# Feature buffer laid out by example and then step; a lot's tokens transposed straight from it

**Profile.** How to read it: one execution, slowest core, us unless ns; L and a number is a source line. 1 busy time by engine, 2 the same in 40 slices (tenths; PEclk the granted TensorE clock), 3 DMA queues, 4 the chain that set the end, 5 groups by cost and what they waited for, 6 DMA issues and landing times.

```text
span 1781.6 us, 36065 instructions
## 1 busy us (share of the span) xinstructions
PE 1694.0 (95%) x14807; PEld 1438.8 (81%) x14807; DVE 1196.2 (67%) x2689; ACT 867.4 (49%) x1873; POOL 409.3 (23%) x294
## 2 busy tenths in 40 slices
PE   8999899899999999999999999999999985699998
PEld 8999788788788888888888878888888863488887
DVE  4555344576856767686677677576856666699998
ACT  4555443354355345435544543454354322277776
POOL 2566100050023005000500310150023005044443
PEclk9999999999999999999999999999999996599999
DMA  8279443433344434334343333433334300000000
GB/s 320 119 257 367 151 157 136 158 141 120 106 156 166 139 120 169 119 119 166 122 162 120 148 138 121 167 140 137 105 138 166 119 10 1 0 17 22 19 19 25
DMA packets 45627, 226.37 MB, mean 127 GB/s; under 512 B 4540, under 2 KB 12696, under 8 KB 23448
## 3 DMA queue, kind: packets, MB, share of 16 engines
q1 hardware_dynamic: 45136, 223.89, 34.4%
q10 hardware_dynamic: 328, 0.18, 0.0%
HBM read 196.92 MB, written 27.13 MB: 126 GB/s over the span
## 4 chain that ended last, share of the span: by engine, by line
PE 75%; DVE 17%; ACT 4%; issue 2%; DMA 2%; POOL 1%; SPq 0%; DVEq 0%; POOLq 0%; ACTq 0%
PE banks L907 27%; PE banks L978 15%; PE banks L961 5%; PE banks L846 4%; PE banks L1203 4%; PE banks L836 3%; DVE arena L1676 3%; PE banks L1042 3%; DVE arena L1886 2%; PE banks L1068 2%; ACT arena L1489 2%; PE banks L897 2%; PE banks L1004 2%; PE banks L952 2%; DVE arena L1727 1%
## 5 line engine op out<-in xcount | busy, mean ns | idle before, releaser
L907 PE MATMUL banks<-xm_high,w_ring 128*128 128x512 f32 x1024 | 332.2, 396 | 4.2 <-DVE xm_low L1703 4.2
L1302 ACT ACTIVATE arena<-banks,col 128x512 f32<-128x512 f32 x256 | 175.6, 689 | 253.2 <-PE banks L907 253.2
L716 POOL TENSOR_TENSOR rstd<-spread,minus_half 128x4 f32<-128x4 f32 x24 | 24.3, 1013 | 911.3 <-DVE spread L1612 738.6
L907 PEld LDWEIGHTS banks<-xm_high,w_ring 128*128 128x128 f32 x1024 | 193.0, 188 | 45.3 <-DVE xm_low L1703 4.4
L907 PE MATMUL banks<-xm_low,w_ring 128*128 128x512 f32 x512 | 200.1, 391 | 0.0
L716 POOL TENSOR_TENSOR rstd<-ss,minus_half 128x32 f32<-128x32 f32 x32 | 172.9, 5431 | 97.8 <-DVE ss L1709 97.8
L1302 ACT ACTIVATE arena<-banks 128x512 f32<-128x512 f32 x192 | 113.7, 597 | 159.8 <-PE banks L886 73.0
L978 PE MATMUL banks<-split,w_out 128*128 128x512 f32 x768 | 190.4, 399 | 0.8 <-issue 0.8
L1676 DVE STREAM_TRANSPOSE arena<-arena 32x512 f32<-32x512 f32 x256 | 179.9, 703 | 4.8
L978 PEld LDWEIGHTS banks<-split,w_out 128*128 128x128 f32 x768 | 139.9, 188 | 37.1 <-issue 8.4
L907 PE MATMUL banks<-w_ring,xm_high 128*128 128x512 f32 x512 | 162.2, 398 | 1.9 <-issue 1.9
(11 more groups left out here) (174 smaller groups left out, 3407.8 us busy)
## 6 DMA issues: line engine op xcount, KB each, us to landing
w_ring<-w_parts SPq DMA_DIRECT2D x136, 1024.0 KB, 5.2
w_out<-w_parts SPq DMA_DIRECT2D x32, 1024.0 KB, 4.8
w_parts<-split SPq DMA_DIRECT2D x43, 512.0 KB, 3.0
arena<-in_L_cond_qkv_w SPq DMA_DIRECT2D x12, 512.0 KB, 10.8
arena<-in_x SPq DMA_DIRECT2D x4, 1024.0 KB, 8.8
out_x<-arena SPq DMA_DIRECT2D x32, 128.0 KB, 1.7
arena<-in_L_cond_out_w SPq DMA_DIRECT2D x1, 2048.0 KB, 10.1
arena<-in_L_cond_ffn_w SPq DMA_DIRECT2D x4, 512.0 KB, 9.0
```

The costliest lines, as they stand in the source:

```text
L716: pool.tensor_tensor(dst, src, minus_half[:, 0:n], ALU.pow).then_inc(dst_ready.sem, 1)
L907: last = mm(ps[:, :], narrow(c, n), wide(c, w), start=((c, n, w) == (0, 0, 0)), stop=((c, n, w) == last_pass))
L1302: act.activation(dst, ps[:, 0:width], func, **kw).then_inc(ring.emptied_sem["act"], 1)
```

**Old kernel.**

- time, median of 3 runs: 1784.33 us (1782.58 to 1785.48)
- the profiled execution's own time: 1783.45 us
- its span: 1781.6 us, mean granted clock 0.977
- busy, share of the span: PE 95%, PEld 81%, DVE 67%, ACT 49%, POOL 23%

**Task.**

```python
x = x + gru(cond, x, ...)                  # scan over the 32 steps: h = (1 - z) * n + z * h
x = x + adaln_block(x, cond, ...)          # layernorm, modulation, 16 heads of 128 over the 32 steps, MLP of 1024
x = x + cond_attention(x, cond, ...)       # rms norm, modulation, 16 heads of 16, output projection
x = x + rk4_net(cond, cond, drive=x, ...)  # scan over the 32 steps, 4 derivatives each, clipped

# GRU cell, for each step t
gi = x[:, t] @ W_ih + b_ih; gh = h @ W_hh + b_hh
r = sigmoid(i_r + h_r); z = sigmoid(i_z + h_z); n = tanh(i_n + r * h_n)
# network, for each derivative at step t
dq = q - q**3 / 3 - p + x[:, t] + tanh(q) @ coupling.T + bias
dp = 0.08 * (q + 0.7 - 0.8 * p)
```

**Patch.**

`x_feat` is allocated as [P, C, B, T] under the name `x_rows_of`, and `x_feat` becomes a view of it with the axes swapped back; for a feature, the 32 steps of an example now lie next to each other. A lot's slice of it is then one contiguous run of 512 elements per feature half, in the order of tokens. `stage`, `x_lot` and the semaphore `staged` are gone; `lead_tokens` transposes from `x_rows_of` itself. In it the two PSUM banks are filled one after the other. `leave2` writes contiguously. All that reads or writes one step or two steps of all examples (the setup evictions, `x_high`, `x_low`, `add_state`, the input products of the first and last step, `drive`, `sum_out`) now steps over 32 elements, 128 bytes, from one example to the next.

```diff
-        x_feat = sb("x_feat", [P, C, T, B])
+        x_rows_of = sb("x_feat", [P, C, B, T])
+        x_feat = x_rows_of[:, :, :, :].rearrange("p c b t -> p c t b")
...
         def x_pair(pair):
-            return x_feat[:, :, 2 * pair - 1:2 * pair + 1, :].rearrange("p c t b -> p c (t b)")
+            return x_feat[:, :, 2 * pair - 1:2 * pair + 1, :]
+        def by_step(ap):
+            return ap.rearrange("p c (t b) -> p c t b", t=2)
...
-        x_lot = view("x_lot", 10752, 1024).rearrange("p (c n) -> p c n", c=C)
...
             def add_state(t, par):
                 pool.wait_ge(h_ready.sem, h_ready.at(t, 4))
-                xt = x_feat[:, :, bass.ds(t, 1), :].rearrange("p c t b -> p c (t b)")
+                xt = x_feat[:, :, t, :]
                 pool.tensor_tensor(xt, xt, h_buf[:, 1 - par], ALU.add).then_inc(x_added.sem, 1)
...
-                pool.tensor_tensor(x_part(1, pair), x_pair(pair), x_part(0, pair).bitcast(F32), ALU.subtract)...
+                pool.tensor_tensor(by_step(x_part(1, pair)), x_pair(pair), by_step(x_part(0, pair).bitcast(F32)), ALU.subtract)...
...
             def lead_tokens(s):
-                to_tokens(ring1, s - 1, "xin", x_lot, staged, s, 0)
+                if s == 0:
+                    pe.wait_ge(x_added.sem, T + 2)
+                    pe.wait_ge(kept_out.sem, 16)
+                x_lot = x_rows_of[:, :, s * LOT_B:(s + 1) * LOT_B, :].rearrange("p c b t -> p c (b t)")
+                for j in range(2):
+                    ps = begin(ring1, s - 1, "xin", j)
+                    for c in range(C):
+                        for gg in range(2):
+                            last = pe.transpose(ps[:, gg * D + c * P:gg * D + (c + 1) * P], x_lot[:, c, (2 * j + gg) * P:(2 * j + gg + 1) * P], ident[:, :])
+                    last.then_inc(ring1.filled_sem, 1)
...
-                act.activation(x_part(0, pair), x_pair(pair), ACT.Copy).then_inc(x_high_ready.sem, 1)
+                act.activation(by_step(x_part(0, pair)), x_pair(pair), ACT.Copy).then_inc(x_high_ready.sem, 1)
...
-            def stage(s):
-                ...
-                for c in range(C):
-                    act.activation(x_lot[:, c, :].rearrange("p (b t) -> p b t", t=T),
-                                   x_feat[:, c, :, bass.ds(s * LOT_B, LOT_B)].rearrange("p t b -> p b t"), ACT.Copy).then_inc(staged.sem, 1)
...
             def leave2(r):
-                    act.activation(x_feat[:, c, :, bass.ds(r * LOT_B, LOT_B)], ps[:, :].rearrange("p (b t) -> p t b", t=T), ACT.Copy)\
+                    act.activation(x_rows_of[:, c, r * LOT_B:(r + 1) * LOT_B, :].rearrange("p b t -> p (b t)"), ps[:, :], ACT.Copy)\
...
-                    if q == 1 and lead_on:
-                        stage(s + 1)
...
-            stage(0)
             lead(0)
```

More of the change, by code:

```diff
@@ L464, in build @@
         xm_ready, xm_high_ready = sem("xm_ready", C), sem("xm_high_ready", C)
-        staged = sem("staged", C)
         fills2 = second_fills()
@@ L701, in x_low @@
                 pool.wait_ge(x_high_ready.sem, x_high_ready.at(pair, 0))
-                pool.tensor_tensor(x_part(1, pair), x_pair(pair), x_part(0, pair).bitcast(F32), ALU.subtract).then_inc(x_low_ready.sem, 1)
+                pool.tensor_tensor(by_step(x_part(1, pair)), x_pair(pair), by_step(x_part(0, pair).bitcast(F32)), ALU.subtract).then_inc(x_low_ready.sem, 1)
             x_low(1)
@@ L1302, in empty @@
                 act.activation(dst, ps[:, 0:width], func, **kw).then_inc(ring.emptied_sem["act"], 1)
-            def stage(s):
-                if s > 1:
-                    act.wait_ge(ring1.filled_sem, ring1.filled(s - 2, "m2", 1))
-                    act.activation(tick[:, 3:4], minus_half[:, 0:1], ACT.Copy)
-                for c in range(C):
-                    act.activation(x_lot[:, c, :].rearrange("p (b t) -> p b t", t=T),
-                                   x_feat[:, c, :, bass.ds(s * LOT_B, LOT_B)].rearrange("p t b -> p b t"), ACT.Copy).then_inc(staged.sem, 1)
             def lead(s):
```

**Outcome.** The kernel needs nearly the same time, 0.4% more.

The changed kernel takes 1791.64 us (median of 5 runs, 1789.94 to 1793.83), the one before 1784.33 us: 7.3 us slower, ratio 1.004 with a 95% interval of 1.0029 to 1.0051. The forecast was 1782.4 us, between 1778 and 1788. Its profiled execution took 1792.39 us, with a span of 1790.5 us, 8.9 us over that of before.

What follows compares the result with a forecast made beforehand. TensorE was taken to bound lots, GRU steps and, with VectorE, the network scan. The sum was 1784.3 - 2.1 + 0.3 + 0.2 = 1782.7 us, a little less for earlier fill evictions: 1782.4 us, between 1778 and 1788.

Steps and rivals of the forecast that it cites:

- TensorE bounds the stages, so the copies within the lots are worth nothing: Lots: TensorE waited for the sixteen ScalarE copies only twice, 1.3 us in all, so the seven pairs gain next to nothing.
- TensorE bounds the GRU: GRU steps: TensorE was taken as the bound, with room left on ScalarE.
- The two copies at the transition come back whole, 2.1 us: Between GRU and first lot: two ScalarE copies stand on the chain with 2.08 us and go whole, -2.1 us.
- A strided read costs ScalarE 0.5 us for 512 elements and 0.13 us for 128, and fits into the gaps: GRU high parts grow from 0.63 to 1.12 us, 64 drive reads by 0.13 us; 0.3 us counted for misfits.
- GpSimd's additions and the setup evictions cost 0.2 us at the two ends of the GRU: Both ends of the GRU: GpSimd's additions and strided setup evictions may add 0.2 us.
- The way to the other side, 1790.4 us: Dearer 128-byte stride or GpSimd doubling: GRU splits add 4.8 us, drive reads 3.2 us; slower outcomes were given 21%.
- the price of a strided write: ScalarE and stride: a strided write was taken to cost far less than a strided read's about 1 ns an element.

**Why the prediction was wrong.**

The main cause of the 7.3 us is a collision of GpSimd with VectorE in the GRU, 5.3 us by the additions of the trace. GpSimd's two operations on the feature buffer got longer with the 128-byte stride, 0.73 to 0.88 us for the addition and 1.27 to 1.53 us for the low part. GpSimd then still ran when VectorE began `difference`, the first operation of the new state (old state minus candidate), whose two operands lie in SBUF, and that operation ended only 0.15 us after GpSimd's, lasting 0.68 and 0.93 us for 0.29. With GpSimd's two operations alone made contiguous, the kernel took 1785.89 us and the steps fell from 5.19 and 4.94 us to 4.83; with the old layout throughout and 0.3 us more of GpSimd's work a step, it took 1790.39 us for 1784.30.

The Trainium skill states this in "SBUF — State Buffer", section "SBUF: two separate sides": VectorE and GpSimd share a pair of ports as an exclusive lock. Of a VectorE operation with two SBUF inputs and a GpSimd operation that reads SBUF, the one that starts first has the pair for its whole instruction, and the other is blocked. The trace agrees: `difference` ends behind GpSimd's end by the same 0.15 us, whatever it overlaps. It agrees as well on which are not touched: VectorE's operations of the same step with an operand in PSUM run beside GpSimd and keep their 0.34 us. The stretched duration is what the runs show; that a port lock is behind it is the account of the Trainium skill.

Point by point:

- *TensorE bounds the stages, so the copies within the lots are worth nothing.* Right as far as it shows: from the first lot's first eviction to the first drive read pass 1365.9 us before (182.77 to 1548.7) and after (191.57 to 1557.5); other profiles differ there by up to 5.6 us, so a microsecond can't be told. But "TensorE bounds the GRU" was read from a chain that showed TensorE alone, of the kernel before: a step of 4.83 us was `101.11 2.68 PE banks L846 x24` and `103.79 2.15 PE banks L836 x18`. By an estimate from the losses, the state of a step came about 0.27 us ahead of its use: a `difference` longer by 0.39 us cost the step 0.12, one longer by 0.64 us cost 0.36. A chain with one engine on it says nothing of how near the next one is.
- *The two copies at the transition come back whole, 2.1 us.* Not whole: 1.4 us. Behind the last addition TensorE was still at the modulation products until 191.04 us, late by the strided products of the last step. From the last addition's start to the first eviction passed 3.45 us before and 2.01 after, still 2.02 with GpSimd alone made contiguous, 1.69 with the products alone, 1.53 with both: then 1.9 us came back.
- *A strided read costs ScalarE 0.5 us for 512 elements and 0.13 us for 128, and fits into the gaps.* Right: 0.63 to 1.12 us, 386 to 506 ns, 0.15 us of idle time left before the tanh, no time lost in the network scan. ScalarE's copies made contiguous alone left the kernel at 1790.93 us.
- *GpSimd's additions and the setup evictions cost 0.2 us at the two ends of the GRU.* This is the step that failed. The evictions did grow, from 0.69 to 1.13 us, and cost nothing. But GpSimd was priced by its own place on the chain, not by what shares a resource with it. Its idle time of 1.6 us lies ahead of the addition, and behind it GpSimd ran until 0.1 us after `difference` had begun: in the direction that mattered there was no room. And its low parts in the middle of the GRU were not in the sum at all.
- *The products of the first and last step* were not in the sum at all. 24 fp32 products with a moving operand of 128-byte stride took 5.50 us for 2.94, and all of step 0's stand on the chain: 2.6 us. Those of the last step cost about 1.0 us more, by an estimate from two other profiles, where no store wait hid it. With that operand contiguous in both steps, step 0's took 2.92 us, and the kernel 1787.06 us.
- *The way to the other side, 1790.4 us*, was near the measured time by luck: 4.8 us for splits that overrun ScalarE's gap, or for a GpSimd twice as slow, and 3.2 us for the drive reads. ScalarE's gap was never overrun and the drive reads cost nothing. GpSimd did set a loss of this size in the GRU, but it grew by a fifth only, and what it ran into was an operation of VectorE.

The sum, from the traces: 5.3 + 2.6 - 1.4 = 6.5 us, and 7.5 us with the estimate of 1.0 us for the last step's products, against 7.3 us measured (interval 5.2 to 9.1 us). The profiled executions differ by more, 8.9 us, since 2.0 us of it are a store that landed late in the GRU's last steps, and 0.4 us another DMA at the start; such waits came and went in the seven profiles without regard to what was edited.

**What to carry to other kernels.**

When a layout is turned so that a rare access gets contiguous, count the accesses on the side that gets strided, on every engine: here 16 copies went away, of which two stood on the chain, and the stores of the lots gained nothing (0.65 us both ways), while 48 fp32 products of the first and last step and GpSimd's 47 operations in the GRU lost. Price an engine that is off the chain by what it collides with: look for GpSimd's last operation before each VectorE operation with two SBUF operands, and for how long ago it ended; 0.1 us is no slack. And where an operation got longer with no wait in front of it, lay the other engines' spans beside it.

**What the runs showed of the hardware.**

**The price of a 128-byte stride depends on the engine.** With 512 elements ScalarE went from 0.63 to 1.12 us, and its PSUM evictions into the strided buffer from 0.60 to 1.17 us; VectorE's went from 0.69 to 1.13 us. The store of a lot in the old layout, which I had read as the price of a strided write, took 0.65 us: it wrote runs of 16 neighbours and strode only between them. GpSimd, slower to begin with, paid only a fifth: 1.27 to 1.53 us for 512 elements with one strided input, 0.73 to 0.88 us for 256 with input and output strided. On TensorE fp32 products start 0.12 us apart with a contiguous moving operand and 0.22 us apart with the strided one (24 products in 2.94 and 5.50 us).

**The strided products ran at the same pace at either clock.** The kernel after had a stretch of 1.2 GHz in the middle of them; the one with ScalarE's part contiguous had not (windows of us: length, PE busy and count, granted clock, DMA share, GB/s; after first, then the other):

```profile
20.00:23.00 3.00, 3.00 (x16) 0.58 1.03 399
```

```profile
20.00:23.00 3.00, 3.00 (x15) 1.00 1.04 395
```

16 products in 3 us at a mean of 0.58 and 15 at full clock, and 5.50 against 5.53 us for the 24: their pace didn't go with the clock. With a contiguous operand the clock does show: the 24 products took 2.92 us in a profile without such a stretch and 4.32 us in one with it. That stretch of lower clock fell to four of the seven profiles, the kernel before with GpSimd longer among them, so it is no effect of the stride. In those four TensorE had stood idle for 2.21 to 2.24 us just ahead of the products, in the other three for 1.88 to 2.05 us.

"SBUF — State Buffer" of the Trainium skill says in "Door 1: The DMA port swizzle" that SBUF is read in lines of 16 bytes and that each access to a new line pays a penalty. Every element at a 128-byte stride is on a new line, and all four engines paid; no run here tried a stride under 16 bytes.
